# The MLP weights are loaded during the first attention and split into high and low parts during the second heads stage

### Which function is being tuned?

```python
def _forward(x, xf_1, xf_2, ...):
    res = x
    h = _layer_norm(x, ln1_scale, ln1_offset)
    x = res + _cross_attention(h, xf_1, wq1, bq1, wk1, bk1, wv1, bv1, wo1, bo1, bias_k1, bias_v1)
    res = x
    h = _layer_norm(x, ln2_scale, ln2_offset)
    x = res + _cross_attention(h, xf_2, wq2, bq2, wk2, bk2, wv2, bv2, wo2, bo2, bias_k2, bias_v2)
    h = _layer_norm(x, ln_mlp_scale, ln_mlp_offset)
    h = jax.nn.gelu(h @ w_fc1 + b_fc1, approximate=False) @ w_fc2 + b_fc2
    return x + h
```

### What does the change do?

Four things. The high parts `fc1h` and `fc2h` now lie over `scores_sb`, which the layer before the two cross-attentions used, and the high part of the GELU's output, `gTh`, takes the ring's place. SyncE issues the loads of `fc1`, its bias and `fc2` after the fifth group of four heads, in the first attention, instead of behind it all. ScalarE's four copies stand behind the first four pairs of the second heads stage. GpSimd's four subtractions stand in the same stage, each ahead of the `head_columns` of the pair after next. The loops over the pairs in ScalarE's and GpSimd's programs are unrolled for it.

```diff
-        fc1h, fc1l = over("fc1h", [P, DC, F], "ring0"), over("fc1l", [P, DC, F], "fc1")
-        fc2h, fc2l = over("fc2h", [P, FC, D], "ring2"), over("fc2l", [P, FC, D], "kT0")
+        fc1h, fc1l = over("fc1h", [P, DC, F], "scores_sb"), over("fc1l", [P, DC, F], "fc1")
+        fc2h, fc2l = over("fc2h", [P, FC, D], "scores_sb", DC * F), over("fc2l", [P, FC, D], "kT0")
...
-        gTh, gTl = over("gTh", [P, FC, HALF * P], "scores_sb"), over("gTl", [P, FC, HALF * P], "AC")
+        gTh, gTl = over("gTh", [P, FC, HALF * P], "ring0"), over("gTl", [P, FC, HALF * P], "AC")
...
-            with sp.Fori(1, ROUNDS) as r:
+            def head_round(r):
+
                 for w in range(SLOTS):
                     sp.wait_ge(vw_mm, SLOTS * (r - 1) + w + 1)
                     sp.wait_ge(bias_added, SLOTS * (r - 1) + w + 1)
                     sp.dma_start(ring[w][:], heads_d[bass.ds(SLOTS * r + w, 1), :, 0:W_MAT].rearrange('a p c -> p (a c)'))\
                         .then_inc(w_in[w], 16)
 
-            sp.wait_ge(x_done, TILES)
+            with sp.Fori(1, H // SLOTS + 1) as r:
+                head_round(r)
+            sp.wait_ge(hT_mm, HALF)
             sp.dma_start(fc1[:], fc1_d).then_inc(mlp_in, 16)
             sp.dma_start(bfc1[:], bfc1_d).then_inc(mlp_in, 16)
+            sp.wait_ge(vblk_now_done, B)
             sp.dma_start(fc2[:], fc2_d).then_inc(mlp_in, 16)
+            with sp.Fori(H // SLOTS + 1, ROUNDS) as r:
+                head_round(r)
...
+            def fc_low(q):
+
+                pool.wait_ge(fc_hi, q + 1)
+                low, w, high = fc_quarter(q)
+                pool.tensor_tensor(low, w, high.bitcast(F32), ALU.subtract).then_inc(fc_lo, 1)
...
-            with pool.Fori(SLOTS + 1, LAYERS * SLOTS) as r:
-                for k in range(2):
-                    head_columns(2 * r + k, 2 * k)
+            for k in range(HP + 2, LAYERS * HP):
+                if k - HP - 2 < 4:
+                    fc_low(k - HP - 2)
+                head_columns(k, 2 * (k % 2))
 
             pool.wait_ge(out_bias_done, 2)
             for n in range(TILES + 2, TILES + 6):
                 if n >= TILES + 4:
                     rstd_of(ln_of1(n), eps1[:])
                 x_plus_bias(n - 2, 1)
-
-                q = n - TILES - 2
-                pool.wait_ge(fc_hi, q + 1)
-                low, w, high = fc_quarter(q)
-                pool.tensor_tensor(low, w, high.bitcast(F32), ALU.subtract).then_inc(fc_lo, 1)
...
-                            if first and layer + 1 == LAYERS:
-                                fc_high(2 * p)
-                                fc_high(2 * p + 1)
...
-            with act.Fori(SLOTS, LAYERS * SLOTS - 1) as r:
-                for k in range(2):
-                    pair1(2 * r + k, 2 * r + k - HP, 2 * k)
+            for k in range(HP, LAYERS * HP - 2):
+                pair1(k, k - HP, 2 * (k % 2))
+                if k - HP < 4:
+                    fc_high(k - HP)
```

### Where does the old version spend its time?

One profiled execution on the slowest core, in us unless ns is written; L12 is line 12 of the kernel. 1 busy time (PEld: TensorE's weight loads), 2 busy tenths in 40 slices (PEclk: granted clock), 3 DMA queues, 4 the chain that ended last, 5 costly groups with the idle time before them and its releaser, 6 DMA issues.

```text
span 388.2 us, 6368 instructions
## 1 busy us (share of the span) xinstructions
PE 371.1 (96%) x2116; PEld 292.6 (75%) x2116; DVE 265.9 (69%) x426; ACT 187.8 (48%) x347; POOL 90.1 (23%) x158
## 2 busy tenths in 40 slices
PE   8799999999999989999999999999799899999997
PEld 7578888888887656666788888885465666789886
DVE  1595976976979887989953433247789999675451
ACT  2267667667667433223445565644442235545230
POOL 1040414404405105211110100000633114616000
PEclk9899999999999999999999999999989999999999
DMA  7951321321321020000003353550000000000001
GB/s 247 372 121 52 108 63 50 108 60 48 109 61 50 11 98 2 1 0 0 2 0 105 111 152 120 169 210 0 2 0 1 0 0 0 2 1 27 28 2 54
DMA packets 13061, 24.72 MB, mean 64 GB/s; under 512 B 5744, under 2 KB 7920, under 8 KB 12656
## 3 DMA queue, kind: packets, MB, share of 16 engines
q1 hardware_dynamic: 11952, 24.12, 19.5%
q10 hardware_dynamic: 1088, 0.31, 0.4%
HBM read 23.38 MB, written 1.05 MB: 63 GB/s over the span
## 4 chain that ended last, share of the span: by engine, by line
PE 80%; DVE 8%; ACT 4%; issue 3%; DMA 2%; POOL 1%; ACTq 0%; DVEq 0%; POOLq 0%
PE bank L1206 31%; PE s_banks L1206 29%; PE bank L1274 3%; PE bank L1500 3%; DMA hcols<-in_heads_dram 2%; PE s_banks L1211 2%; PE bank L1212 2%; PE bank L1213 2%; PE bank L1211 2%; PE s_banks L1213 2%; PE s_banks L1212 2%; DVE pxm L1059 1%; DVE sm L1050 1%; ACT pxm L677 1%; DVE mx L1043 1%
## 5 line engine op out<-in xcount | busy, mean ns | idle before, releaser
L1206 PE MATMUL bank<-VW,pT 128*128 128x256 f32 (+1 forms) x256 | 60.5, 389 | 3.0 <-ACT pT L684 2.3
L1206 PE MATMUL s_banks<-ctxT,ring 128*128 128x256 f32 x240 | 59.0, 379 | 0.0
L1206 PEld LDWEIGHTS bank<-VW,pT 128*128 128x128 f32 x256 | 48.1, 193 | 12.8 <-issue 4.3
L1206 PE MATMUL s_banks<-AC,hT 128*128 (+1 forms) x124 | 56.1, 593 | 0.3 <-issue 0.3
L1206 PEld LDWEIGHTS s_banks<-ctxT,ring 128*128 128x128 f32 x240 | 44.9, 190 | 6.3 <-issue 0.5
L926 DVE COPY VW<-bank 64x512 f32<-64x512 f32 (+1 forms) x32 | 21.8, 683 | 40.2 <-PE bank L1206 39.9
L684 ACT COPY pT<-bank 128x512 f32<-128x512 f32 x32 | 17.5, 589 | 64.9 <-PE bank L1500 64.9
L370 POOL TENSOR_TENSOR ve<-mv,eps 128x1 f32<-128x1 f32 x20 | 3.8, 190 | 162.5 <-DVE mv L809 162.5
L1206 PEld LDWEIGHTS s_banks<-AC,hT 128*128 128x128 f32 x124 | 23.2, 190 | 22.9 <-issue 22.2
L1206 PE MATMUL bank<-ring,vT 128*128 128x256 f32 x128 | 32.7, 380 | 0.0
L589 ACT COPY VW<-bank 64x512 f32 (+1 forms) x32 | 18.6, 581 | 25.3 <-PE bank L1206 25.1
(11 more groups left out here) (153 smaller groups left out, 750.3 us busy)
## 6 DMA issues: line engine op xcount, KB each, us to landing
ring<-in_heads_dram SPq DMA_DIRECT2D x32, 512.0 KB, 3.5
fc<-in_fc_dram SPq DMA_DIRECT2D x2, 1024.0 KB, 6.5
X<-in_x_tok_dram SPq DMA_DIRECT2D x1, 1024.0 KB, 10.4
out_dram<-X SPq DMA_DIRECT2D x8, 128.0 KB, 1.9
xT<-in_xT_dram SPq DMA_DIRECT2D x1, 768.0 KB, 11.6
w<-in_w_dram SPq DMA_DIRECT2D x1, 640.0 KB, 5.1
rows<-in_rows_dram SPq DMA_DIRECT2D x4, 128.0 KB, 9.8
ctxT<-in_ctxT_dram SPq DMA_DIRECT2D x1, 256.0 KB, 2.7
```

The source lines that it names most:

```text
L1206: return nc.tensor.matmul(out, lhsT, rhs, start=(k == 0), stop=(k == n - 1), **kw)
```

### How fast was the old version?

| what | before |
|---|---|
| time, median of 3 runs (range) | 390.44 us (389.29 to 390.56) |
| profiled execution: time, span | 390.04 us, 388.2 us |
| busy share: TensorE, VectorE, ScalarE, GpSimd | 96%, 69%, 48%, 23% |
| TensorE busy in 225 to 250 us (second heads stage) | 25.00 of 25 us |
| VectorE, ScalarE, GpSimd busy in 225 to 250 us | 7.26, 14.34, 0.57 us |
| TensorE busy in 262 to 302 us (start of the second attention) | 35.25 of 40 us, granted clock 0.96 |
| TensorE busy in 145 to 185 us (first attention) | 39.63 of 40 us, granted clock 1.00 |
| granted clock in 282 to 287 us | 0.66 |
| `fc_high`, L705, four copies of 128x1024 | 1.06 us each, first at 274.8, last at 286.2 us |
| `fc_low`, L485, four subtractions of 128x1024 | 2.35 us each, first at 275.9, last at 298.4 us |
| L1059, division by the sums, on VectorE | 1.22 us in the first attention; 3.01 us at 279.36 us |
| loads of `fc1` and `fc2` | 1 MB each, 6.5 us from issue to landing |

### What did the forecast say?

TensorE was taken as saturated in the second heads stage but starved in the second attention's first tiles. Removing 2.73 and 2.99 us there (5.7 us), with 0.2 us allowed for the heads stage, gave 384.9 us, range 383.3 to 387.3.

### What happened to the run time?

Change in run time: -1.1%.

The changed kernel takes 386.23 us (median of 4 runs, 385.45 to 386.38) against 390.35 us of the kernel before in the same comparison. The ratio is 0.9888, with a 95% interval of 0.9851 to 0.9926: faster by 4.1 us. The profiled execution has a span of 384.3 us against 388.2 us.

The account below looks back on a forecast made before the run.

Parts of the forecast that it names:

- the price in the heads stage: Second heads stage: the four copies and four subtractions are now paid there, mostly in idle engine time; 0.2 us allowed.
- the gain in the attention: First tiles of the second attention: TensorE's 2.73 us wait and 2.99 us of lateness after it go, 5.7 us in sum.
- 2.73 us wait: Start of the second attention: TensorE waits for VectorE's division; weights would be ready before its scores finish, saving 2.73 us.
- 2.99 us more: Two tiles after the wait: 19.61 us against 16.62 in the first attention, from a lower clock and VectorE stretched beside subtractions.
- The prediction's chain in the attention: Second attention's first tiles: copies delay ScalarE's exponential, VectorE's division waits for it and runs beside a subtraction, TensorE waits 2.73 us.
- whether the copies fit into ScalarE's idle time: Second heads stage: each copy delays ScalarE 1.06 us per pair; 1.13 us idle before one eviction lets it catch up.
- the strongest way to a slower kernel: Second heads stage: copies and subtractions delay evictions TensorE needs, four pairs at some 2 us, 8 us, ending at 392.8 us.

### Why was the prediction right, and which term was mis-sized?

**The main cause.** The kernel is faster because two kinds of helper work left the first tiles of the second attention: ScalarE's rounding copies, which stood ahead of an exponential, and GpSimd's subtractions, beside which VectorE was held up. With both put back in the attention and all else of the change kept, it took 390.11 us, which the comparison cannot tell from the time of before (390.42 us); so the earlier load, the new buffers and the unrolled loops gave nothing that can be seen. The relieved stretch went from 39.94 to 34.12 us, a gain of 5.82 us, and the heads stage, where the work went, gave 1.89 us back. The forecast was 384.9 us and the median 386.23, 1.3 us more: the price in the heads stage was 1.7 us above what was allowed for it, the gain in the attention 0.1 us above its forecast, and the rest lies within the spread of the runs.

**The gain of 5.7 us in the attention: right, 5.82 us measured.** The prediction had TensorE's 2.73 us wait for VectorE's division by the sums go, and 2.99 us more over the two following tiles. After the change the division is ready at 280.69 us, before TensorE's scores end at 281.50, and the wait is gone (2.89 us by the start times); the two tiles take 16.68 us instead of 19.61, 2.93 us less. The prediction put those down to a lower clock and to VectorE beside two more subtractions. Both are in the traces, but their shares are not shown. It left out that in the kernel before two more copies stood ahead of the next tile's exponential too, where VectorE waited 1.31 us and now waits 0.52.

**Each of the two kinds costs something, and together they cost more.** The relieved stretch takes 34.11 us where neither stands in the attention (from 262.83 to 296.94 us in the kernel whose subtractions were moved still later), 35.35 with the copies alone, 37.19 with the subtractions alone and 39.94 with both. So the copies alone cost 1.24 us, the subtractions alone 3.08 us, and both 5.83 us, 1.51 us more than the sum. That excess arises in TensorE's first long wait, before the clock falls. With neither there, the division ends 0.81 us before TensorE needs it. The subtractions alone stretch it by 0.62 us (1.84 for 1.22), which that reserve hides. The copies alone make it 1.87 us late (a wait of 2.67 for 0.80), and 1.11 us reach TensorE. With both, the late division begins 0.4 us after the second subtraction has begun, takes 3.00 us, and TensorE is 2.88 us late, 1.8 us more than for the two alone. Over the two tiles that follow both together cost 2.9 us, 0.3 us less than the two alone.

**What the clock costs is not shown.** Only behind the joined wait of 2.7 us does the granted clock fall, to 0.66 on average over 5 us; with single waits of 0.95, 1.53 and 1.17 us it stayed at 1.00. From the transpositions to the next scores TensorE then took 6.16 us (282.59 to 288.75), and 4.89 us at full clock (281.50 to 286.39, in the changed kernel). But at the next transposition, where the kernel with the subtractions alone waits 1.53 us for VectorE at full clock, the one with both waits for nothing that its trace shows: the division ends at 292.35 us, just as the scores do. So part of the slower products may only stand where TensorE would have waited; no run separates the two.

**The prediction's chain in the attention was right too.** It took VectorE's wait of 2.67 us as the copies' doing. With the subtractions cut to strips that wait stood at 2.67 us while the division took its usual 1.22 us, and with the copies alone moved away it was 0.80 us while the division still took 1.84 us; so the copies made the wait and the subtractions the 3.01 us.

**The price in the heads stage: mis-sized, 0.2 us forecast and 1.89 us measured.** The prediction asked whether the copies fit into ScalarE's idle time and whether VectorE's evictions would be stretched. The copies did fit. The evictions were not touched: the one at 240.22 us, which lies wholly within a subtraction, took 0.68 us. So the strongest way to a slower kernel that the prediction named, late evictions at some 2 us for each of four pairs, did not come. What was held up and cost time were two others: the layer norm's normalization (0.41 to 2.37 us) and a bias sum (0.47 to 1.97 us). The prediction never named the bias sum, though SyncE may load a ring buffer only after it. The two sums ended at 225.65 and 228.15 us and not at 223.74 and 224.74 us, the next loads of the ring came late, and TensorE waited 0.92 and 0.47 us for them. The prediction counted on VectorE idling for microseconds between its evictions; its timeline of before is dense from 222.8 to 224.7 us, just where GpSimd came free.

**That this placement is the cause of the loss is shown.** With the same four subtractions begun two pairs later and behind the query bias, where VectorE waits for TensorE, the kernel took 384.44 us, 1.8 us less than the changed one; the two waits of TensorE were gone, and 0.4 us at one load of its weights was left. The four copies and the early load of the MLP's weights were still in place, so they did not make the loss.

**What holds VectorE.** In every trace here an instruction of VectorE that begins beside a subtraction either keeps its time or runs until shortly after the subtraction's end: the normalization (0.33 to 0.41 us alone) ends 0.14 to 0.16 us after it, the bias sum (0.47 us) 0.28 us after it, the division (1.22 us) 1.08 us after it. The reductions (1.24 us), the reciprocal (0.25 us) and the eviction from PSUM (0.68 us) keep theirs. The division and the bias sum have two tensor inputs in SBUF, and the normalization goes from SBUF to SBUF. The Trainium skill, page "SBUF — State Buffer", section "Who interferes with whom", says that VectorE shares a pair of ports with GpSimd that one of them holds for a whole instruction, that a VectorE instruction with two SBUF inputs (beside a GpSimd instruction that reads SBUF) or in a two-port mode needs it, and that a reduction never does. The traces agree, though none shows in which mode the normalization ran: the normalization that began at 222.89 us ended at 225.26, 0.15 us after the subtraction that had begun 0.14 us ahead of it. The other order shows as well: the subtraction at 225.27 us, begun while a bias sum of 0.47 us ran, took 2.60 us instead of 2.35.

### What carries over to other kernels?

When work moves from a saturated stretch to an "idle" engine, look at what it holds up on the neighbouring engine there, instruction by instruction: GpSimd's 2.35 us subtraction cost nothing beside evictions and reductions of VectorE, and up to 2.0 us beside instructions with two SBUF inputs or a normalization in SBUF (0.41 us became 2.37). Follow each instruction that may be held up to all that its semaphore releases; here an off-path bias sum released a load. Put such work where the neighbour waits for something else: begun two pairs later and behind the query bias, the same subtractions took 1.8 us less of the kernel's time.

### What did the runs show of the hardware that was not expected?

A wait of TensorE of 2.7 us was followed by a lower granted clock (1.00 up to 282 us and 0.50 from 282.5 to 285 us, in the kernel with both kinds of work put back; 0.66 as the mean of 5 us), while waits of up to 1.53 us left it at 1.00. Being held up goes both ways and by whole instructions: GpSimd's subtraction that began 0.09 us after a bias sum of VectorE took 2.60 us and not 2.35, and in the kernel with the subtractions alone put back an addition of GpSimd that began beside the division took 1.71 us and not 0.73.

The cost of two delays was not their sum: 1.24 and 3.08 us alone, 5.83 us together. The one moved the division so late that it met the full length of the other, and the reserve of 0.81 us ahead of TensorE could hide only one of them.
